# Signs written in place, and setup work moved into the first layer, in a two-layer kernel

### What does this kernel compute?

```python
x = x + conv_layer(group_norm(x))        # signs of the input, grouped 3x3 conv, leaky relu, batch norm,
                                         # added to half the channels, batch norm, signs, second 3x3 conv,
                                         # leaky relu, batch norm, added again
x = x + deformable(group_norm(x))        # depthwise 3x3 -> offsets and masks (8 groups x 9 taps),
                                         # four bilinear corners of each tap, weighted sum, output projection
```

### What does the change do?

ScalarE writes the signs straight into `cin`, in four activations of 64 lanes in place of two of 128, and `sg` and its transfers go. The weights of the second convolution are prepared in the block of the first pass, after the first pair's statistics; the first x loads are issued ahead of them. The constants, cleared tiles and shift matrices of the deformable layer get an owner, `Kept`, and are prepared in the first pass; `abuf` is cleared by GpSimd in the deformable layer's own block. The second pass's first inputs are loaded at the end of the first pass, its sync queue loads l1 and x ahead of the stores of x3 and l2, and the deformable layer's first two input pieces are loaded near its end. The general path's setup moves inside its branch.

```diff
+    def load_constants(self, sp):
+        sp.dma_start(self.cst[:, :, :], self.con3).then_inc(self.con_in, 16)
+        sp.dma_start(self.wts[:, :], self.wts3).then_inc(self.con_in, 16)
+        sp.dma_start(self.ombt[:, :], self.omb_d).then_inc(self.con_in, 16)
+        for k in range(2):
+            sp.dma_start(self.vbt[:, k, :], self.vpb).then_inc(self.con_in, 16)
+
+    def clear(self, pool):
+        pool.memset(self.xp[:, :], 0.0)
+        pool.memset(self.omin[:, :, :, :], 0.0)
+        pool.memset(self.vbd[:, :, :, :, :, :, :], 0.0)
+        pool.memset(self.l2h[:, :, :], 0.0)
+        pool.memset(self.eps[:, 0:1], EPS)
+        pool.memset(self.eps[:, 1:2], -0.5)
+        pool.memset(self.minus1[:, :], -1.0)
+        pool.memset(self.far[:, :], 0.0).then_inc(self.cleared, 1)
+        pool.wait_ge(self.cleared, 1)
+
+    def make_shifts(self, dve):
...
+    def load_piece(self, sp, q, k):
+        at = slice(PIECE * k, PIECE * (k + 1))
+        sp.dma_start(self.y[:, bass.ts(q % 2, 1), at].rearrange("p a f -> p (a f)"),
+                     self.x.rearrange("(q s) c f -> q (s c) f", s=S)[bass.ts(q, 1), :, at].rearrange("a p f -> (a p) f")).then_inc(self.xl_in[k % 2], 16)
+        sp.dma_start(self.x3h[:, k % 2, :],
+                     self.x3_d.rearrange("(q s) c f -> q (s c) f", s=S)[bass.ts(q, 1), :, at].rearrange("a p f -> (a p) f")).then_inc(self.xl_in[k % 2], 16)
+        for s in range(S):
+            sp.dma_start(self.l2h[64 * s:64 * s + CO, k % 2, :],
+                         self.l2_d[bass.ts(q, 1), CO * s:CO * (s + 1), at].rearrange("a c f -> (a c) f")).then_inc(self.xl_in[k % 2], 16)
...
-        def move_signs(eng, u, done):
-
-            for t in range(2):
-                for h in range(2):
-                    eng.dma_start(cin[64 * t:64 * t + 64, u, 1 + HH * h:1 + HH * (h + 1), :],
-                                  sg[64 * h:64 * h + 64, u, t, :, :]).then_inc(done, 16)
+        def write_signs(act, p, u, t, bias):
+
+            for h in range(2):
+                lanes = slice(64 * h, 64 * h + 64)
+                a = act.activation(cin[64 * t:64 * t + 64, u, 1 + HH * h:1 + HH * (h + 1), 1:1 + W],
+                                   rows(xt[lanes, buf(p), t, :].rearrange("p a f -> p (a f)")),
+                                   ACT.Sign, bias=gs[lanes, u, 3, t:t + 1] if bias else 0.0)
+            return a
...
+                load_x(sp, 0, x_in[0])
+                load_x(sp, 1, x_in[1])
+                sp.wait_ge(par_in, 32)
...
                 sp.wait_ge(w_zero, 2)
...
                 sp.wait_ge(x_in[0], NX)
                 load_x(sp, 2, x_in[0])
-                signs(0, 0)
+                kept.load_constants(sp)
                 with sp.Fori(0, pairs // 2 - 2) as i:
                     for u in range(2):
-                        step(2 * i + u, u, False)
+                        step(2 * i + u, u)
                         settle(sp)
                         sp.wait_ge(used_ok, 2 * i + u + 1)
                         load_x(sp, 2 * i + u + 3, x_in[1 - u])
-                step(pairs - 4, 0, False)
+                step(pairs - 4, 0)
                 sp.wait_ge(used_ok, pairs - 3)
                 load_x(sp, pairs - 1, x_in[1])
-                step(pairs - 3, 1, False)
-                step(pairs - 2, 0, False)
-                step(pairs - 1, 1, True)
+                for u in range(2):
+                    sp.wait_ge(l1_out[u], 16)
+                    sp.dma_start(lin[:, u, :], l1_d[u, :, :]).then_inc(l1_in[u], 16)
+                step(pairs - 3, 1)
+                sp.wait_ge(used_ok, pairs - 2)
+                load_x(sp, 1, x_in2[1])
+                step(pairs - 2, 0)
+                step(pairs - 1, 1)
+                sp.wait_ge(used_ok, pairs)
+                load_x(sp, 0, x_in2[0])
...
                 channel_stats(0, 0, 0)
                 group_stats(0, 0)
+                dve.memset(wf[:, :, :], 0.0).then_inc(w_zero, 1)
+                split_weights(dve, 1, 12, 5)
+                kept.make_shifts(dve)
                 with dve.Fori(0, pairs // 2 - 1) as i:
                     for u in range(2):
...
+                kept.clear(pool)
...
                     act.wait_ge(neg_ok, p + 1)
-                    wait(act, signs_in[u], NS * i)
                     for t in range(2):
-                        a = act.activation(sg[:, u, t, :, 1:1 + W],
-                                           rows(x_of(p, t)),
-                                           ACT.Sign, bias=gs[:, u, 3, t:t + 1])
+                        a = write_signs(act, p, u, t, True)
                     a.then_inc(sign_ok, 1)
...
-                    pe.wait_ge(signs_in[u], NS * i + NS)
+                    pe.wait_ge(sign_ok, p + 1)
...
-                def x3_and_signs(p, u):
+                def store_x3(p, u):
 
                     sp.wait_ge(sign2_ok, p + 1)
-                    move_signs(sp, u, signs2[u])
                     for h in range(2):
                         for s in range(S):
                             at = 64 * h + CO * s
...
 
                 def step(p, u, last):
                     if not last:
-                        x3_and_signs(p + 1, 1 - u)
+                        store_x3(p + 1, 1 - u)
                     sp.wait_ge(leaky2_ok, p + 1)
                     for h in range(2):
                         sp.dma_start(l2_d[bass.ts(p, 1), :, h * HALF:(h + 1) * HALF].rearrange("a q f -> (a q) f"),
                                      lt[64 * h:64 * h + 64, u, :]).then_inc(l2_out[u], 16)
 
-                for p in range(2):
-                    load_x(sp, p, x_in2[p])
-                    load_l1(p, p)
                 sp.wait_ge(x_in2[0], NX)
                 load_x(sp, 2, x_in2[0])
-                x3_and_signs(0, 0)
+                store_x3(0, 0)
                 with sp.Fori(0, pairs // 2 - 2) as i:
                     for u in range(2):
-                        step(2 * i + u, u, False)
                         load_l1(2 * i + u + 2, u)
                         settle(sp)
                         sp.wait_ge(x3_out[u], NX * i + NX)
                         load_x(sp, 2 * i + u + 3, x_in2[1 - u])
-                step(pairs - 4, 0, False)
+                        step(2 * i + u, u, False)
                 load_l1(pairs - 2, 0)
                 sp.wait_ge(x3_out[0], NX * (pairs // 2 - 1))
                 load_x(sp, pairs - 1, x_in2[1])
+                step(pairs - 4, 0, False)
+                load_l1(pairs - 1, 1)
                 step(pairs - 3, 1, False)
-                load_l1(pairs - 1, 1)
                 step(pairs - 2, 0, False)
+                sp.wait_ge(x3_out[0], NX)
+                sp.wait_ge(l2_out[0], NL)
+                for k in range(2):
+                    kept.load_piece(sp, 0, k)
                 step(pairs - 1, 1, True)
...
-                    wait(act, signs2[u], NS * i)
-                    act.activation(sg[:, u, 1, :, 1:1 + W], rows(x_of(p, 1)), ACT.Sign)
+                    write_signs(act, p, u, 1, False)
                     settle(act)
                     act.wait_ge(x3a_ok, p + 1)
-                    act.activation(sg[:, u, 0, :, 1:1 + W], rows(x_of(p, 0)),
-                                   ACT.Sign).then_inc(sign2_ok, 1)
+                    write_signs(act, p, u, 0, False).then_inc(sign2_ok, 1)
 
...
-                    pe.wait_ge(signs2[u], NS * i + NS)
+                    pe.wait_ge(sign2_ok, p + 1)
...
-        con_in, cleared3, band_clear, shifts, lines_in = map(sem, ("con3_in", "cleared3", "band_clear", "shifts", "lines_in"))
-        with nc.Block() as block:
-            @block.sync
-            def _(sp):
-                sp.dma_start(cst[:, :, :], con3).then_inc(con_in, 16)
-                sp.dma_start(wts[:, :], wts3).then_inc(con_in, 16)
...
-                sp.wait_ge(band_clear, 1)
-                for u in range(2):
-                    sp.dma_start(w_d[u, :].rearrange("(l z) -> l z", z=LINE), abuf[:, u, 0, 0:LINE]).then_inc(lines_in, 16)
-                sp.wait_ge(con_in, 5 * 16)
-                sp.wait_ge(lines_in, 2 * 16)
-
-            @block.vector
-            def _(dve):
-                dve.memset(abuf[:, :, :, :], 0.0).then_inc(band_clear, 1)
...
-                for k in range(PIECES):
+                for k in range(2, PIECES):
                     load_piece(0, k)
+                sp.wait_ge(band_clear, 1)
+                for u in range(2):
+                    sp.dma_start(w_d[u, :].rearrange("(l z) -> l z", z=LINE), abuf[:, u, 0, 0:LINE]).then_inc(lines_in, 16)
...
+                pool.memset(abuf[:, :, :, :], 0.0).then_inc(band_clear, 1)
                 deviation(0)
...
+                act.wait_ge(lines_in, 2 * 16)
...
                 with sp.If(far > 0):
+                    for to, fr in ((cst[:, :, :], con3), (wts[:, :], wts3), (ombt[:, :], omb[0:TP, :]),
+                                   (vbt[:, :], vpb[0:TP, :])):
+                        sp.dma_start(to, fr).then_inc(con_in, 16)
```

(206 more changed lines are left out.)

### Where does the old version spend its time?

How to read it: one execution, slowest core, us unless ns; L and a number is a source line. 1 busy time by engine, 2 the same in 40 slices (tenths; PEclk the granted TensorE clock), 3 DMA queues, 4 the chain that set the end, 5 groups by cost and what they waited for, 6 DMA issues and landing times. The chain is left out here.

```text
span 3274.8 us, 116147 instructions
## 1 busy us (share of the span) xinstructions
PE 2788.1 (85%) x47624; PEld 2283.9 (70%) x47624; DVE 2114.6 (65%) x3114; ACT 2026.7 (62%) x4321; POOL 1900.8 (58%) x1450
## 2 busy tenths in 40 slices
PE   3888837777629999999989999999999999999992
PEld 2555525565428887888878778887888878878882
DVE  3445422222359878797887968778797877969660
ACT  1222112222248887888877877887888877878860
POOL 0000000000148888888887888888888888878870
PEclk9999968888869999999999999999999999999996
DMA  4555368888436766666666666666676666666552
GB/s 105 148 145 143 99 158 208 201 217 209 119 126 189 204 194 194 197 198 191 204 193 189 202 187 188 199 196 201 187 202 193 202 194 184 199 192 194 172 169 69
DMA packets 476972, 586.45 MB, mean 179 GB/s; under 512 B 175768, under 2 KB 420960, under 8 KB 476512
## 3 DMA queue, kind: packets, MB, share of 16 engines
q1 hardware_dynamic: 358240, 488.14, 54.1%
q10 hardware_dynamic: 118272, 91.76, 8.8%
HBM read 351.92 MB, written 201.14 MB: 169 GB/s over the span
## 5 line engine op out<-in xcount | busy, mean ns | idle before, releaser
L1251 PE MATMUL acc_p<-abuf,vbd 128*32 128x102 f32 (+7 forms) x27648 | 1088.2, 333 | 113.8 <-DMA abuf<-weight_scratch 110.4
L1251 PEld LDWEIGHTS acc_p<-abuf,vbd 128*32 128x32 f32 (+1 forms) x27648 | 907.1, 144 | 295.8 <-DMA abuf<-weight_scratch 128.0
L1088 ACT ACTIVATE dwt<-xp,wts 128x224 f32<-128x224 f32 x2016 | 799.7, 482 | 107.0 <-ACT wst L1111 101.7
L164 PE MATMUL cv<-cin,wb 128*64 128x392 bf16 x6912 | 636.3, 348 | 150.1 <-DMA cin<-sg 150.1
L960 DVE TENSOR_TENSOR pr<-mh_p,ht 128x864 f32<-128x864 f32 x672 | 668.9, 1051 | 23.2
L164 PEld LDWEIGHTS cv<-cin,wb 128*64 128x64 bf16 x6912 | 449.7, 115 | 330.6 <-issue 98.9
L1230 PE MATMUL win_p<-pr,smat 128*128 128x160 f32 x4032 | 610.4, 306 | 10.4 <-POOL pr L1046 8.5
L1230 PEld LDWEIGHTS win_p<-pr,smat 128*128 128x128 f32 x4032 | 555.9, 190 | 30.9 <-POOL pr L1046 8.9
L1029 POOL TENSOR_TENSOR dwt<-dwt 128x896 f32<-128x896 f32 x224 | 512.0, 2286 | 4.7 <-ACT dwt L1088 4.7
L1043 POOL TENSOR_TENSOR pr<-pr 128x576 f32<-128x576 f32 x224 | 317.1, 1416 | 283.3 <-DVE pr L960 283.3
L1172 PE MATMUL om_p<-wts,omin 64*64 64x216 f32 x3584 | 378.6, 351 | 2.4 <-issue 2.4
(11 more groups left out here) (137 smaller groups left out, 2820.2 us busy)
## 6 DMA issues: line engine op xcount, KB each, us to landing
abuf<-weight_scratch SPq DMA_DIRECT2D x1568, 120.0 KB, 2.6
weight_scratch<-wst ACTq DMA_DIRECT2D x224, 400.0 KB, 3.6
xt<-x SPq DMA_DIRECT2D x128, 392.0 KB, 8.5
rows_scratch<-vsb SPq DMA_DIRECT2D x224, 128.0 KB, 3.2
vbd<-rows_scratch SPq DMA_DIRECT2D x896, 32.0 KB, 2.8
cin<-sg SPq DMA_DIRECT2D x128, 203.0 KB, 3.5
x_scratch<-xt SPq DMA_DIRECT2D x64, 392.0 KB, 5.4
y<-x SPq DMA_DIRECT2D x64, 392.0 KB, 4.0
```

Source lines behind the costliest of these rows:

```text
L164: mm = pe.matmul(cv[c][64 * h:64 * h + 64, 0:CN], wb[:, layer, j, k, :], cin[:, u, r:r + CR, k % 3:k % 3 + W], start=(k == 0 and j == 0), ...
L1088: ins = act.activation(dwt[:, j % 2, k, :].rearrange("p (r w) -> p r w", w=W), image[:, r:r + BR, k % 3:k % 3 + W], ACT.Identity, scale=dw ...
L1251: mm = pe.matmul(acc_p[32 * (2 * s + b):32 * (2 * s + b) + 32, 0:TN].rearrange("p (k w) -> p k w", w=W)[:, k0:k1 + 1, x0:x1], vbd[0:K, 1 - ...
```

### How long did it take before?

| what | value |
|---|---|
| measured, median of 3 | 3279.19 us |
| profiled execution, its own time | 3276.55 us |
| its span in the trace | 3274.8 us |
| TensorE busy in the span | 2788.1 us (85%) |
| TensorE, VectorE, ScalarE, GpSimd busy from 930 to 3180 us | 2110.57, 1782.60, 1810.06, 1865.13 us |
| granted clock from 49 to 385 us, 445 to 880 us, 930 to 3180 us | 0.96, 0.87, 0.98 |
| signs moved from `sg` to `cin` | 128 issues, 203.0 KB each |
| x loaded in the first layer | 128 issues, 392.0 KB each |
| x3 stored | 64 issues, 392.0 KB each |

### Did it help?

Run time went down by 7.1%.

The changed kernel takes 3049.01 us, the median of four runs (3043.57 to 3056.34). The kernel before took 3282.87 us beside it, and the ratio is 0.9292 with a 95% interval of 0.9263 to 0.9321. The forecast was 3098 us, and its range, 3060 to 3140 us, ended 11 us above the measured time. One count above was also wrong: a convolution is 216 matmuls a pair, and the 432 that the text and the prediction name are two pairs. The 18 us that the prediction gives for one pair are right for 216 matmuls at the higher clock.

A forecast was written before the change was run, and what follows sets the result against it. The prediction saw no single bound, with TensorE busy nearly all the time in the deformable layer, left unchanged. Its gains, 15 + 23 + 82 + 5 + 25 + 31 = 181 us, gave 3098 us, between 3060 and 3140.

The forecast's parts named there:

- the 432: Second pass: TensorE's own matmuls for one pair, said to fit in about 18 us of the 26.5 us.
- this ring: Second pass, sync queue: x3 store, l2 store, only then the l1 load; TensorE waits for it, a pair every 26.5 us.
- the size of the second pass: Second pass: DMA engines, 0.78 busy, and TensorE then bind near 21 us a pair; 15 times 5.5 is 82 us.
- a seventh fewer bytes: Second pass: the new order also drops a seventh of the bytes, counted within the 82 us.
- The end: Kernel's end: eight issues of zeroes take 28.75 us, plus landing; skipping them gains 31 us.
- the earlier start: Start: input requested near 4.5 us instead of 19.98, some returned by weight work before the second pair's statistics; 15 us.
- a faster first pass: First pass: VectorE's statistics stay in the ring; a gain of 5 us is counted.
- Between the passes: Before the second pass: preloading and signs without copies bring the first activation and first matmul sooner; together 23 us.
- the preloads: Between the passes: the first activation waits for l1 and x until 438.13; preloading takes away about 12 us.
- the deformable layer's start: Deformable layer's start: constants, memsets and loads from about 891 us on go away; 25 us.
- The forecast's way to a slower kernel: Deformable layer: denser work lowers its clock from 0.98 to 0.87, adding some 250 us, giving 3350 us; chance of slower 0.01.

### Why the direction was right and the size was not

**The main cause, the second pass.** Its 16 pairs took 417.3 us before and 293.4 us after, 124.0 of the 225.9 us that the two traces differ by. The change moved the loads of l1 and x ahead of the stores in the second pass's sync queue. Before, the loads for a pair stood behind the stores of the pair ahead of it, which wait for that pair's signs, and so each pair waited for the last one and for the landing of a transfer. One turn of it in the kernel before: stores of x3, stores of l2, load of l1, ScalarE's wait for it, and the next signs, for which the next stores wait (start, length, engine, line, operation, idle before and its releaser).

```profile
503.86 5.15 SPq L514 DMA_DIRECT2D x_scratch<-xt  x4
...
509.21 2.94 SPq L523 DMA_DIRECT2D l_scratch<-lt  x2
512.32 1.42 SPq L504 DMA_DIRECT2D lin<-l_scratch  x1
...
521.71 1.69 ACT L590 ACTIVATE lin<-lin,af,sc 128x1568 f32<-128x1568 f32 x1 [6.86 <-DMA lin<-l_scratch]
...
525.07 1.51 ACT L599 ACTIVATE sg<-xt 128x1568 bf16 x1
526.49 1.50 ACT L602 ACTIVATE sg<-xt 128x1568 bf16 x1
```

With the old order alone put back into the changed kernel, the time rises from 0.9292 to 0.9710 of the time before, 137 us (3177.27 us; 3049.01 us with the new order), and the second pass goes from 293.4 to 428.1 us. The prediction named this ring, and it is confirmed.

**The step that failed is the size of the second pass.** The prediction said that the transfer engines, busy for 0.78 of a 26.5 us pair, would together with TensorE bind a pair near 21 us once the ring is open, a gain of 82 us. Measured are 124.0 us: no wait is left, and TensorE is busy in 293.00 of 293 us, 18.3 us a pair. The transfers did not bind. 0.78 of 26.5 us is 20.7 us, and that is the transfers' time with the copies of the signs still among them; less the seventh of the bytes that the prediction itself took off, it is 17.7 us, which is under the 18 us that it gave for TensorE. In the changed kernel they were busy for 0.91 of the window and moved 246 GB/s, against 197 before, without holding anything up.

**The clock's part in this pass** stood nowhere in the forecast. The waits had a second price: the same 3456 matmuls took 326.84 us, 20.4 us a pair, at a mean granted clock of 0.87 before, and take 293.00 us at 0.99, so that 34 of the 124 us are the clock and 90 are the waits. By an estimate from these numbers, had the clock stayed as it was, the pair would have stayed near 20.4 us, and the forecast's 21 would have come out close for another reason than the one it gave. The mean is low where TensorE idles in every pair (0.87 before, and 0.87 with the old order put back), 0.94 where it idles in every second one (with the copies put back), and 0.99 where it does not idle. It lies between two levels, 1.2 and 2.4 GHz: with the old order put back, the granted clock is 0.50 from 582 to 586 us, behind 5.36 us of idle, and 1.00 from 563 to 576 us, amid the matmuls. The Trainium skill says in "TensorE: Matmul & The Clock Gate", Part 1, that the throttled state is the default and that activity releases it; by that rule the clock should be higher once the idle is gone, and the trace agrees.

**Direct signs.** The prediction took a seventh fewer bytes as part of the pass's gain. Alone, on the old order, they gain nothing: 3177.27 us with direct signs and the old order, 3177.60 us with copies and the old order. With the new order they are worth 0.9465 - 0.9292 of the time before, about 57 us (3102.69 us with the copies back): the copies' pass carries the same 246 GB/s, at a share of 0.92, for 47 us longer, and TensorE waits 33 us for the copies. Whether their bytes or their place behind the loads costs this wasn't tried apart. So the 124 us are not a sum of two separate gains; the order has to come first.

**The end.** 31 us were forecast for skipping the eight stores of zeroes, from 28.75 us of issues and little for the landing; 45.6 us were gained. With the general path's setup put ahead of its branch again the kernel takes 3089.39 us, and its sync queue waits 13.8 us more after the 28.64 us of issues. The landing was priced at some 2 us and took 13.8.

**The start and the first pass.** 15 us were forecast for the earlier start and 5 for a faster first pass; 13.3 us came in all. The first matmul of the first convolution starts 21.5 us earlier (27.55 against 49.00), but VectorE now prepares weights and shift matrices ahead of the second pair's statistics, waiting 6.55 and 6.76 us for their transfers, and TensorE waits 7.10 us: its first two and a half pairs take 64.0 us where they took 53.9. The 5 us did not come: the next 12 pairs took 268.8 us before and 268.4 after, as VectorE's statistics still release TensorE there. That the new work on VectorE gives back 8 us is read from the trace and wasn't tried by itself.

**The stretches between stages.** Between the passes 21.1 us came for a forecast of 23: ScalarE's first activation comes 9.5 us sooner after the first pass, by the preloads, for which 12 were forecast, and the first matmul comes 11.6 us sooner after that activation, for 11. Direct signs are the smaller part of the second: with the copies put back in the second pass and the rest of the change kept, 13.5 us lie between that activation and the matmul, against 9.5 in the changed kernel and 21.1 before. At the deformable layer's start 24.4 us came for 25, of which 2.5 are lost again before the flag. The forecast's way to a slower kernel was that denser work would lower the deformable layer's clock; it stayed at 0.98.

All in all, 13.3 + 21.1 + 124.0 + 24.4 - 2.5 + 45.6 = 225.9 us between the two spans, where the forecast had 181. Of the 45 us between these sums the second pass has 42 and the end 15; the first pass takes 7 back, and the stretches between the stages and the deformable layer 5.

### What carries over to other kernels?

On a queue that works in order, look at what each load stands behind: a load placed after a store that waits for results becomes part of the chain of results. Here moving it up was worth 137 us, and taking the copies out of the chain without moving it was worth nothing. When a stage leaves such a ring, count it at its slowest engine's time, at the clock that this engine has when it no longer waits. Before naming the transfers as the bound, take off the bytes that the change removes, and divide the rest by what they have moved at a share near one. By this trace, work put "beside" a first stage costs time where it stands ahead of that stage's next step on the engine that paces it.

### What did the hardware show beyond that?

ScalarE's sign of 1568 elements a lane takes 1.51 us on 64 lanes (1509 to 1516 ns in the second pass of the changed kernel) and 1.50 to 1.51 us on 128 (in the kernel before): half the lanes save nothing, so that four half activations cost 6.1 us where two whole ones cost 2.9.

The zero stores are 116.3 KB each, from 61 lanes, and the sync queue spends up to 5.1 us on issuing one (median 4.7 us), where a 392 KB load in the deformable layer takes 0.35 us. All eight, 0.95 MB, took 28.64 + 13.8 = 42.4 us, which is 22 GB/s, against 246 GB/s in the second pass. A stretch of the kernel before from among them (length, busy of PE, PEld, DVE, ACT, POOL, granted clock, DMA share, GB/s):

```profile
3240.00:3256.00 16.00, 0.00 (x0) 0.00 (x0) 0.00 (x0) 0.00 (x0) 0.00 (x0) 0.50 0.07 24
```

The busy share of the 16 transfer engines is 0.07 at 24 GB/s, about one engine's worth (1/16 is 0.06). The Trainium skill, "DMA: Bandwidth & Descriptors", says in the section "Why a DMA increments its semaphore by 16 and not by 1" that a transfer goes over the largest number of engines up to 16 that divides the slowest dimension of both sides. 61 is a prime, so by that rule it is one engine, and the share of 0.07 agrees. The page's table of specifications has about 27 GiB/s for one engine, which is 29 GB/s; the trace has 24, somewhat less. A store of another shape wasn't run.
